# The sums of the 16x16 attention in quarters instead of halves, and new orders of work

## The diff under test

Each sum is taken over a quarter of the heads, after each of POOL's four products, so 32 operations of 128x512 replace 16 of 128x1024 in each batch. The counts of the DVE semaphore of stream B follow (34 instead of 26 for a batch). The strings of order of all five engines are new: DVE's has 448 steps of B instead of 320, PE's has 899 idle steps instead of 905, and the other letters are as many as before, in other places. Cut to its core:

```diff
-PARTED = 2
-CHAINED = {"a": 5, "b": 26, "c": 7, "d": 7}
+PARTED = 4
+CHAINED = {"a": 5, "b": 34, "c": 7, "d": 7}
 POOL_CHAINED = {"a": 5, "b": 5, "c": 8, "d": 4}
 
 PE_ORDER = (
-    "AFFAAASASAAAAAAAAFFFAAAFFFAAAFFFAAAFFFAAAAAAAFFAFAFFAFAFAFFFFAFFFFFFFFFFFFFFFFFFFAFFFFAAAFFFFFFFFFF"
+    "AFFAAASASAAAAAAAAFFFAAAFFFAAAFFFAAAFFFAAAAAAAFFAFAFFAFAFAFFFAFFFFFFFFFFFFFFFFFFAFFFAAAFFFFFFFFFFFFFF"
...
 DVE_ORDER = (
-    "AASSASAAAAAAAAAAAAAAAAAAAABBAABBBABBBBABBBABBBAABABABABABABBABABBBABABABAABBBBBBBABBABBABCCBAACABBB"
+    "AASSASAAAAAAAAAAAAAAAAAAAABBAABBBBBABBBBBBBABBBABBBBABBABBBABABBAABBBBABABBABABBBABBBBABAAABBBBBBBAB"
...
```

More of the change, by code:

```diff
@@ new lines @@
+    "AFFAAASASAAAAAAAAFFFAAAFFFAAAFFFAAAFFFAAAAAAAFFAFAFFAFAFAFFFAFFFFFFFFFFFFFFFFFFAFFFAAAFFFFFFFFFFFFFF"
+    "FFFFFFFFFFFFFFFFFFFFFFAFFFBABBABABAAAAAAAAAFFFAAAFFAAAFFFAAAAAAAAABABAFAFFFAFAFFFFFABFFABFBFFFFFFBFB"
+    "ABABBABBAFFFFFFFFFFFFFFFFCFFFFFFFFCFFFFFFFCFFFFBFCFABCACBACABBCAAACAAACACAAFFFACAAFFFAACAACACAAACAAC"
+    "AAAFFAFFFFAFFFFFFFAFFFAFAFFFAFFFFFFFFFFFFFFFFFFFFBFFFBFFFCFFFFFFCFFFFFFAFFFCFBACBABAFBBFFFFFFFFFBBFF"
+    "BFBBFFFFFFFAFFFADDDDDCDADDDCDDADDCDDDBDCDDBCDDDBCDDBDCDDDDDDDCDDDDCDDDBDCAACADDCAAADDACDDAADDDCACDAA"
@@ new lines @@
+    "DDFACADDACDDDDADDDDADAFDFFFFFDDADDDDADDAADACBCDABCDAFFFFFFCFFFFBDFABAFFBAFFFFABABABBFFBFBBFFFAFFFADD"
+    "DADDDCADDDCFFFFCDDFDCDDFDFFDCDDFDFDFFDFDBDFDADBDDADDDCDADCABBCBDDDDCDDDDCDDDDCDDDDCADCDADDDCDACDDDCD"
+    "DACDDADDAADDDAAFFFFFDFDDDADDDADAADACAFFFFFFCFDFACAAFFCFABAABAAAAFFAFAFBAFABABABBFFBFBDDDBADBADDBDADA"
+    "DCDDFFCFFDFCDDDFFDFFDFCDDDFFDFFCDDDBCDDADBCDDDACDDABACBDDDCDDDBACADDADCDDADDACDDAADCDCDDADDCDDAACDDD"
+    "ADDADADDADDDAADDDDADDAFADCAACADACDABACFABDFAFFFFFAFAFAFFFFFFFFFBFABFBFFFFFFBFBABABBADDDBBADFDFFFFFFD"
@@ new lines @@
+    "FFDFDFFFFFFCFFDFDCDDFDCDDFDFDFFDCDDFDFDFFCDDDBCDDADBCDDDACDABABCDDDBDCDAADADDCDDADDACDDAADDCDDACDDAA"
+    "CDDACDAACADDDAADDAAFFDDADDDDADDADDAACCDADAFFCFADFCFABDABFADAFDFAFFBFFFBFFFBFFFFFFABABBADDDBADBDBBFFF"
+    "FFFFFFFFFDFFFFFFDFDFFDFDFDFCDDFACDDDFCDDACDDDACDDDABCDDBDACDDADBDACDBAACABDDDCDDDACDDADDCDDAACDDAADD"
+    "DCACADDCAACDAADAAADDDDADDDDDDADADADFADFAFFCFFFFFFCFDDCFDADFFFCFABABADFFFFDFFFFFFFBFDBABABBDABBABBBDF"
+    "FFFFFFFFFFFFFFFDDDFFFFDFFDFDFFDFDFDFCDDFFCDDDFCDDFDCDDFDFDBCBBCBBCDDDFFFFFFFCDDDFFFFFCDFFFFFFFCDDDFF"
@@ new lines @@
+    "FFFDFFCFFFFFFFFFFFFCFFDDDFFDFCDDDFFDFFFFDCDFDFCDDFFFDCDDFDCDDFFFDDDFFFDFDDDFFFFFFFDFDDDFFFFDFDDDFFFD"
+    "FDDDFFFFCFFFFFFFCFDDFFFFCFDFBCFBDFFFFFFDFFFDFFFFFFBFFFBFBFFFFFFFFBFBFBFBFBFBBFFFFDDDFFFFFFDFFDFDFFDF"
+    "DFDFFCDDFDCDDFDCDDFDCDDFDCDDFDFCDDFFFFCDDFFDFFFFCDDFFDFFFFCFFFFFFFCFDDDFFCDDDFFDCDFFFDDCDDFFFDCDFDFC"
+    "DDCDDFFCDDDFFFDFDDDFFFFFFFDFDDDFFFFDFDDDFFFFFFFCFFFFFFCFDDFFFFCFDDCFDFDFDFFFFFFFDFFFFFDFFFDFFFFFFFFF"
+    "FFFFFFFFFFFFFFFFFFFFFFFFFFFFFFFFFFFFDDDFFDFFDFDFDFFDFDFFDFDFDFFDFDFFDFDFDFFDFDFFDFDFDFFDFDFFDFDFDFFD"
@@ L72 @@
+    "FDFFDFDFDFFFFFFFFFFFDDDFFDFDFDFDFDFFFFDDFFFDFDFFDFDFFDFDDDFFFDFDDDFFFDFDDDFFFDFDDDFFFFDFDDDFFFDFDDDF"
+    "FFDFDFDFFFFFFFDFFFFFDFFFD"
 )
 ACT_ORDER = (
[L74 to L81, removed]
+    "ASAAAAAAAAAAAAAAAAAAAAAAAAAAAAAABABABAAAAAAABABAAABAABAAAABABABAABABAAAABACBACBCABCAAAAAAAAABABAAACA"
@@ new lines @@
+    "ACABAAABCAAAABCCBACBACCBACABAAAAABABCACABCBCDDDDDADAADDBADDADDBDDADDDCDADDCADDDDBDDDDDDCDDABDDDDDDAD"
+    "DACCDABACBCCBDABCABDAAAAAABACCCACBABABAAAAADDDDDDDDDDBDDDDADDADDADDBDCDADDDCDDDDADDDCDDADDBDDDDDABCC"
+    "ADCCCADCBAABAAABABABAAAAAABCCACBACBABAAAAADDDADDDAADDADBDDDDADDBDCDDDADDCDDDDDADDDCDDBADDDDDDDADDBCC"
+    "DAACAACCBADCBAADBABABAAAABCCACBACBABAAAAADDAADADDDABDDDDDDABDDDDDDACDDDDACDADDDBCDDADDDDDDADDBACCDDA"
+    "ACADDCCDABCABDABBADBAAAAAABACBCACBAACAABAAAAADDDDDDDDBADDDDBDDADDDCADDCDADCDDADADDBDDDDDAADBDACCDDAC"
@@ L82 @@
+    "DDCCDDABCABDABDBABAADAADBBCCCBCBBDBDDDDDDDDCDDDDDCDDDDDDDDDDCBDDDDDDDDDDBDDCCDDCDDCCBDCBDBBDBBCCCCDD"
+    "DDDDDDDDDDDCDDDDCDDDDDDDCDDDDDDDDCCDDCDDCCDDDDCDDDDDDDDDDDDDDDDDDDDDDDDDDDDDDDDDDDDDDDDDDDDDD"
 )
 DVE_ORDER = (
-    "AASSASAAAAAAAAAAAAAAAAAAAABBAABBBABBBBABBBABBBAABABABABABAABBABABBBABABABAABBBBBBBABBABBABCCBAACABBB"
-    "BCBBACBABCBABACBAABCAABCBAACBBABACABBABBBABBABCABBACBABBBABBBBBBBDDDDDDDDDDDDDDDDDDDBCDDDCDDDDDDDCDD"
-    "DCBBAADCBBBCBCBABCBBCBBABCABBAABCBBBAABBABABBBAABCDAABDABACABABBBBABBBBBBADDDADDDADDDDDDDDDDDDDDDDDD"
@@ L87 @@
[L87 to L91, removed]
@@ L92 @@
-    "BBBBBDBBDBDDDDDDDDDDDDDDDDDDDDCDDCDDDCDDDCDDCDCCCCCCCCDDDDDDDDDDDDDDDDDDDDDDDDDDDDDDDDDDDDD"
+    "AASSASAAAAAAAAAAAAAAAAAAAABBAABBBBBABBBBBBBABBBABBBBABBABBBABABBAABBBBABABBABABBBABBBBABAAABBBBBBBAB"
+    "BABBABCCBAACABBBBCBBBBBABCBABCBABABCBBAABCBABABCBAABCABABBBBABCABBBABBBBBABBBCABBBACBABBBABBBBBBBDDD"
+    "DDDDDDDDDDDDDDDDBCDDDCDDDDDDDDDDCDBCBAACABBBCBBBCBBABBCABBABABCBBBBAABCBBABABBBBCABABBBBBCAABBBBBABB"
+    "BBDABCDABBBABBBABBBBBADDDADDDADDDDDDDDDDDDDDDDDDDDDCBDDCDDDCAABDCBBBBBCBBCBBCBACBBCBBBBBACBBBBABCABA"
@@ new lines @@
+    "BBBBBBCAABBBDABABBBBBDAABBBBCAABAAAABBBBABBBBDDDDBBADBADDDADDDDDDDDDDDDDCDDDCDDDCDDDBCDDAADCBACBBBBC"
+    "BBBABCBBABCBABABBBBCBBBBABACBBBBBAABBCAABBBBABABBBBBBABDBACABDAABBBBBBBABBADBDBDDDADDDDDDDDDDDDDDDDD"
+    "CDDDCDDDCDBDDCDAADCBBABBBCBBBBBACBBABBCBABABCBBBAABCBBBBAABCBBABABBCAABBBBBBABBBBBABACDABDABBBBBABBA"
+    "DBDABBDBDDDDDDDDDDDDDDDDDDAACADDDCDDDCDDBBDDACDBDCABBCBBBABCBBBACBBAACBBBBBABCABBBBAACBBABABBBBCABBB"
+    "ABBBABBBBBBBACBADBBBBABBABBABBDBDDDDDDDDDDDDDDDDDDDDDCBBCBBBCBBDDDCBDBCBDDDBCDBDDDCBDBCBBBCBBBBCBBBB"
@@ L93 @@
+    "BCBBBBBCBBBBBBBBBBBBBCBDDBBBBBBBBBBBDDDDDDDDDDDDDDDDDDDDDCDDCDDDCDDDCDDDCDCCCCCCCCDDDDDDDDDDDDDDDDDD"
+    "DDDDDDDDDDDDDDDDDDD"
 )
 POOL_ORDER = (
[L95 to L98, removed]
@@ L99 @@
-    "BACBBCBBBCBBCBCBCBCBCBCBBBBBBBBBBCBBBBBCBBBBBBCBCCCBBDDBCCCCCCCDDD"
+    "ASASAAAAABBBABBBBBBBBBBBBBBBBBBBBBBBBBBBBBBBBBABACABABCBBBBACBCBBBCBCBBCBBCBBBCBBBBBBBBBBCBBBBBBCABD"
+    "BCCCCAAABCBBCBBBBCCABCBCBCBBCBBBCBBBBBBBBBBBBCBBBBBBCBBCBBCCCDABDCAACBABBBBCABCBCBCBCBCBCBBBBBBBBBBB"
+    "CBBBBBBCBBBBBBCDCCCDBBABCAACBABCBCABCBCBBCBBCBBCBBBBBBBBBBBCBBBBBBCBBBBBBCCCBCDBADBCAACBABCBBCABCBBC"
+    "BBBCBBCBCBBBBBBBBBBBCBBBBBCBBBBBCCCCBBDADAABACBBCACBBCBBCBCBBCBCBBCBBBBBBBBBBCBBBBBBCBBBBBBCCCCBBAAD"
@@ L100 @@
+    "BCDBBCBBBCBCBCBBCBBCBCBBCBBBBBBBBBCBBBBBCBBBBBBCCCBCBDDBCCCCCCCDDD"
 )
 SP_ORDER = (
-    "LLLKOKLOKLKOLOKLKOKOKOO"
+    "LLLKKOLOKLKOLKLOKOKOKOO"
 )
```

## What the kernel has to compute

```python
q = (h @ Wq + bq).reshape(b, t, H, HD)                  # H = 16, HD = 8
kv = ((h @ Wdown + bdown) @ Wup + bup).reshape(b, t, H, 2 * HD)
k, v = jnp.split(kv, 2, axis=-1)
att = jnp.einsum('bthd,btgd->bthg', q, k) / np.sqrt(HD).astype(np.float32)
att = jax.nn.softmax(att, axis=-1)                       # 16 x 16 for each token
out = jnp.einsum('bthg,btgd->bthd', att, v).reshape(b, t, D)
x = x + (out @ Wo + bo)
```

## Where the time went without the edit

| | us |
|---|---|
| median of 3 runs | 1133.21 (1125.42 to 1143.19) |
| the profiled execution | 1141.23, span 1139.5 |
| PE busy | 1027.8 (90%), 7081 instructions |
| DVE busy | 758.2 (67%), 1700 instructions |
| POOL busy | 685.4 (60%), 822 instructions |
| ACT busy | 544.6 (48%), 1434 instructions |
| the costliest group, idle steps (psA<-ident) on PE | 260.4 |

### Its profile

The page is one execution under the profiler, slowest core; times in us unless marked ns, Lnnn a source line. Parts: engine busy times, 40 slices in busy tenths (PEclk is TensorE's granted clock), DMA queues, the critical chain, the costliest instruction groups (busy, mean ns, idle before and its releaser), DMA issues.

```text
span 1139.5 us, 19306 instructions
## 1 busy us (share of the span) xinstructions
PE 1027.8 (90%) x7081; PEld 813.8 (71%) x7115; DVE 758.2 (67%) x1700; ACT 544.6 (48%) x1434; POOL 685.4 (60%) x822
## 2 busy tenths in 40 slices
PE   2698789969979998999999998989999999999997
PEld 1596687858756876678667775876778786886874
DVE  2313864884888489865987697859886984871441
ACT  2124135225546535753585367645674347237144
POOL 9204945966489538962798289836983897202100
PEclk9699899989999899989999999999999999999999
DMA  4000000001400140005000400050005000400500
GB/s 81 23 11 1 1 10 1 1 1 38 56 1 2 42 61 1 1 11 93 1 1 36 68 1 1 4 100 1 1 1 93 1 1 29 65 1 1 93 1 10
DMA packets 32334, 26.98 MB, mean 24 GB/s; under 512 B 5040, under 2 KB 30192, under 8 KB 32240
## 3 DMA queue, kind: packets, MB, share of 16 engines
q1 hardware_dynamic: 32240, 25.75, 12.8%
HBM read 17.35 MB, written 8.39 MB: 23 GB/s over the span
## 4 chain that ended last, share of the span: by engine, by line
PE 59%; DVE 16%; POOL 12%; issue 6%; ACT 6%; DVEq 0%; another core or an unknown queue 0%; ACTq 0%; POOLq 0%
PE psA L1346 29%; PE psD L1346 12%; PE psC L1346 9%; PE psB L1346 6%; DVE neg_max L1306 5%; POOL prod L652 3%; DVE acc L1233 1%; DVE bn L1055 1%; DVE space_a L1071 1%; POOL space_c L446 1%; PE psA L1351 1%; POOL space_c L448 1%; ACT x L748 1%; DVE score L1155 1%; PE psC L1351 1%
## 5 line engine op out<-in xcount | busy, mean ns | idle before, releaser
L1346 PE MATMUL psA<-ident 128*128 128x128 f32 x1810 | 260.4, 280 | 0.6 <-DVE space_a L1071 0.3
L1346 PEld LDWEIGHTS psA<-ident 128*128 128x128 f32 x1810 | 245.8, 195 | 19.6 <-issue 5.3
L748 ACT ACTIVATE space_d<-psD 128x512 f32<-128x512 f32 x264 | 145.8, 600 | 60.9 <-PE psD L1346 35.8
L652 POOL TENSOR_TENSOR prod<-qkv 128x512 f32<-128x512 f32 x128 | 163.5, 1304 | 17.8 <-DVE qkv L1146 17.8
L663 POOL TENSOR_TENSOR prod<-score,qkv 128x512 f32<-128x512 f32 x128 | 161.7, 1296 | 8.9 <-ACT score L748 8.9
L1306 DVE TENSOR_REDUCE neg_max<-psD 128x1 f32<-128x512 f32 x256 | 157.4, 678 | 12.7 <-PE psD L1346 12.5
L599 POOL TENSOR_TENSOR var_eps<-mv,eps_ln 128x4 f32<-128x4 f32 x32 | 6.4, 201 | 210.3 <-DVE mv L1060 210.3
L1346 PE MATMUL psC<-space_c 128*128 128x128 f32 x608 | 88.9, 285 | 9.0 <-POOL decay L450 7.1
L1346 PE MATMUL psA<-space_a 128*128 128x128 f32 x576 | 81.0, 290 | 17.0 <-DVE space_a L1071 14.4
L1346 PEld LDWEIGHTS psA<-space_a 128*128 128x128 f32 x576 | 75.0, 202 | 25.6 <-DVE space_a L1071 11.6
L1346 PEld LDWEIGHTS psC<-space_c 128*128 128x128 f32 x608 | 78.5, 195 | 20.7 <-POOL decay L450 13.2
(11 more groups left out here) (272 smaller groups left out, 2116.4 us busy)
## 6 DMA issues: line engine op xcount, KB each, us to landing
parts<-qk_part SPq DMA_DIRECT2D x16, 384.0 KB, 2.3
q_stack<-parts SPq DMA_DIRECT2D x48, 128.0 KB, 4.3
k_stack<-parts SPq DMA_DIRECT2D x48, 128.0 KB, 7.5
x_in<-in_L_attn_x SPq DMA_DIRECT2D x8, 256.0 KB, 3.4
out<-y SPq DMA_DIRECT2D x8, 256.0 KB, 2.4
experts<-in_L_ffn_We SPq DMA_DIRECT2D x1, 512.0 KB, 8.4
w_L_attn_Wq<-in_L_attn_Wq SPq DMA_DIRECT2D x2, 64.0 KB, 2.3
w_L_attn_Wk<-in_L_attn_Wk SPq DMA_DIRECT2D x2, 64.0 KB, 2.2
```

The source lines that it names most:

```text
L652: gp.tensor_tensor(prod_qk(j)[:, some], q[:, some], k[:, some], ALU.mult).then_inc(qk_done.sem, 1)
L748: return nc.scalar.activation(out, in_, func, **more)
L1346: return pe.matmul(out, lhsT, rhs, start=start, stop=stop)
```

## Timing with the edit

Run time went down by 1.1%.

The kernel after took 1122.0 us (median of 17 executions, 1115.25 to 1125.85), the kernel before beside it 1134.19 us (17 executions, 1125.42 to 1149.34). The ratio is 0.9893 with a 95% interval of 0.9873 to 0.9913: about 12 us less. The profiled execution of before (1141.23 us) is 7 us longer than its median and that of after (1119.35 us) 3 us shorter, so the two profiles lie further apart than the two kernels.

The account below looks back on a forecast made before the run. No one engine bounds the kernel where the change acts; POOL paces the 16x16 attention. Terms of +3, -4 and -1 us gave about -2 us, hence 1131 us, range 1118 to 1146 us.

Parts of the forecast that it names:

- The sum of -2 us: Whole kernel: +3 us for added DVE time, -4 us for latency, -1 us for earlier evictions, about -2 us.
- The price of the quarters: DVE's sums in the 16x16 attention: two quarters take 1.24 us where one half took 1.155, about 11 us over 128 pairs.
- "About 4 us" of latency: End of heads-out before TensorE takes the result: sums end about 0.54 us sooner, once in each of 8 batches.
- worth more than that either way, and the rows don't price them: New orders of all engines: worth more than the -2 us in either direction, given no size, making the range wide.
- The strongest case for slower: DVE's 11 us all delay evictions TensorE awaits, displaced idle steps cost clock: 1146 us; over 2% slower had chance 0.06.
- DVE's extra 11 us: DVE's added time from quarter sums: perhaps 2 to 4 us reaches the end, as other streams' evictions queue behind it.

## Review

### Why the prediction was right and where it was wrong

The prediction said 1131 us, 2 us less than before; the measured time is 1122.0 us. The direction and the range (1118 to 1146 us) held, the size didn't: it was 12 us. The main cause is the new orders of work together with the quarters. With quarters in the old orders the kernel took 1131.3 us (ratio to before 1.0004, 0.9963 to 1.0045), with halves in the new orders 1130.4 us (0.9976, 0.9933 to 1.002), and with both 1122.0 us (0.9893): neither does it alone.

**The direction was in part luck.** The sum of -2 us was made without the orders, of which the prediction said that they could go either way. That the quarters alone came out at 1131.3 us doesn't confirm the sum either: the interval of that ratio reaches some 4 or 5 us to both sides of no change.

**The price of the quarters was right.** It estimated 0.67 us for a sum of 512 elements and 11 us more of DVE time; the sums took 0.671 and 0.674 us, and 163.9 instead of 152.8 us in all.

**"About 4 us" of latency, from shorter sums at the end of each batch.** With the quarters alone, in the old orders, neither the price nor the gain shows in the ratio; by the medians the kernel took 1131.3 us beside 1136.9 for before. In the new orders the kernel with quarters took 1119.8 us, and with halves, and the reciprocals of the softmax in PSUM, 1124.7 us on the same chip: 4.9 us. So the size may be right in an order laid for it. But where in the batch these 5 us are won no run shows, and as the first kernel still has its reciprocals in SBUF, they aren't a clean price of the quarters.

**A row was not read.** The prediction counted the sums on DVE and not the operation behind them, the multiplication by the reciprocals. It took 1.04 us on average for 128x128, where the same operation took 0.287 us with one operand in PSUM: the rest was waiting for POOL, which reads SBUF at the same time. Of 32 instances 31 took at most 1.33 us; one took 9.88 us, beside eight products without a gap, and TensorE stood idle for 7.91 us. That one is the stall. Putting the reciprocals into PSUM takes all these waits away. In the old orders, with halves, this brought 3 us by the medians (1135.4 to 1132.1) and nothing by the ratio (0.9995, 0.9964 to 1.0027). In the new orders, with halves, it brought the time from 1130.4 to 1124.7 us. So some 5 us hang on it there; the two were measured on different chips, and as the kernel after has a long wait (7.02 us) in one profile and none over 1.38 us in another, the share is not sharper than that. How many of the 5 us are the one stall, and how many the short waits, isn't shown.

**The step that failed: "worth more than that either way, and the rows don't price them".** This was said of the new orders. They got no term in the sum, and they are the largest part of the gain. With halves and the reciprocals in PSUM, the two sets of orders took 1132.1 and 1124.7 us on the same chip, 7.5 us apart. With halves and the reciprocals in SBUF, so with the stall, the new orders gave only about 3 us by the ratio (0.9976), and with quarters in both kernels about 12.5 us (1.0004 to 0.9893). So they pay once the waits are shorter, by the quarters or otherwise. On one chip the steps in turn are 3.3 us for the reciprocals in PSUM, 7.5 for the orders, and 4.9 for the quarters with the reciprocals back in SBUF, from 1135.4 to 1119.8 us by the medians; by the ratios, 0.6, 7.2 and 4.5 us. In another sequence each step would come out otherwise.

**How the orders do it, as far as shown.** In the profiles of the pair with halves and the reciprocals in PSUM, TensorE idles as long with either set of orders (101.0 and 102.0 us), and is busy 12.9 us less with the new ones, at a granted clock of 0.973 instead of 0.963. At the lower clock the same eight matmuls took 2.50 us instead of 1.44. Span times what is missing from 1 is 1135.9 x 0.037 = 42.0 us against 1124.0 x 0.027 = 30.3 us, about the difference of the spans (11.9 us). But the profile with the old orders is of the longest of twelve executions. Over all their executions the gap in clock was smaller (0.9710 and 0.9744); among the executions of one kernel the time falls by some 1.2 us (standard error 0.1) for each 0.001 of clock, so I estimate that 4 of the 7.5 us come through the clock and the rest through shorter waits. This split is an estimate and was not tested: waits lower the clock and also cost time themselves. That the clock is a cause of time was shown by taking the idle steps out of the kernel after: 1145.4 us at a mean clock of 0.890 instead of 1119.8 to 1122.0 us at 0.975 to 0.976. The Trainium skill, "TensorE: Matmul & The Clock Gate", Part 1, says that the gate is set by how busy the array has recently been; the trace agrees, as the mean clock was 0.890 and not 0.975 without the idle products. The strongest case for slower had the displaced idle steps cost clock: the clock did move, but up.

**DVE's extra 11 us didn't show.** They were forecast to delay evictions by 2 to 4 us. DVE's busy time was 758.2 us before and 757.0 after, because the multiplication took 12.3 us less; the subtraction in the softmax, which waits for POOL in the same way, took 4.6 us more. What the 11 us cost by themselves no run shows.

### What to carry to other kernels

In rows of DVE beside a busy POOL, compare the mean of each operation with two SBUF inputs with its shortest instance: a mean of 1.04 us over a least of 0.29 us was a port here, and the one instance of 9.88 us had to be looked for by itself. Putting one small operand in PSUM took the wait of that operation away, but the next operation with two SBUF inputs then waited longer (0.742 to 1.012 us on average), and only what another engine waits for comes back as time. Where fixed orders are relaid together with a change, the orders want a term of their own, read from TensorE's holes and from the clock in the stretches behind them. To test two changes that were made together, run each alone: if neither pays, they may still pay together, as here.

### What the runs showed of the hardware

- A DVE `tensor_tensor` with both inputs in SBUF waited beside POOL's products, in 31 of 32 instances for about one product at most (0.29 to 1.33 us in all, even in the middle of eight products without a gap). Now and then it waited for many: 9.88 us beside eight of them, 7.02 us in another execution, ending 0.14 and 0.15 us after POOL paused. What decides isn't shown. With one input in PSUM all 32 took 0.286 to 0.289 us.
- DVE's sums, with one SBUF input, didn't wait for POOL: 0.63 to 0.69 us for 512 elements and 1.16 to 1.22 us for 1024, with POOL busy for most of them.
- The kernel with 899 idle steps is faster than the same without them by 23 to 26 us (1145.4 against 1122.0 and 1119.8 us), at a granted clock of 0.975 to 0.976 instead of 0.890 on average.
- The same wait of 1.55 us for the same copy was followed in one execution by a granted clock of 0.60 over ten microseconds, and in another, of a kernel with the same orders, by 1.00.
- The kernel before varies from 1122.7 to 1152.6 us over 29 executions, and from 1126.6 to 1137.6 us over 12 with the reciprocals in PSUM. That the stall makes this spread fits, but wasn't shown.
